# Channel products two units ahead across batch boundaries, with a second z array for the last unit of a batch

**Profiler page.** One profiled execution on the slowest core, in us unless ns is written; L12 is line 12 of the kernel. 1 busy time (PEld: TensorE's weight loads), 2 busy tenths in 40 slices (PEclk: granted clock), 3 DMA queues, 4 the chain that ended last, 5 costly groups with the idle time before them and its releaser, 6 DMA issues.

```text
span 422.1 us, 14790 instructions; the slowest of 8 cores (413.9 to 422.1 us)
## 1 busy us (share of the span) xinstructions
PE 360.7 (85%) x6116; PEld 348.7 (83%) x6116; DVE 243.2 (58%) x535; ACT 196.2 (46%) x376; POOL 20.3 (5%) x42
## 2 busy tenths in 40 slices
PE   0000999999998989989999988999988989999996
PEld 0000988999998989989889987999988889999996
DVE  2788647997563519976555429876565412333343
ACT  0010066444445595433437694244437496554561
POOL 0000300000000000000000000000000000000000
PEclk9999999999998999999999999999999999999999
DMA  7999999999999979999999999999996473666525
GB/s 203 323 333 340 314 326 332 323 321 344 279 318 317 309 261 297 339 351 300 326 296 263 331 288 304 331 326 324 333 321 223 127 269 116 236 227 235 209 104 200
DMA packets 17922, 119.47 MB, mean 283 GB/s; under 512 B 2496, under 2 KB 3008, under 8 KB 6976
## 3 DMA queue, kind: packets, MB, share of 16 engines
q1 hardware_dynamic: 13392, 86.01, 66.4%
q0 software_dynamic: 4464, 32.51, 18.9%
HBM read 84.95 MB, written 33.55 MB: 281 GB/s over the span
## 4 chain that ended last, share of the span: by engine, by line
PE 79%; SPq 7%; issue 5%; DMA 4%; DVE 3%; ACT 1%; POOL 1%; DVEq 0%; ACTq 0%; POOLq 0%
PE ps_hw L416 51%; PE ps_c L393 27%; DMA masks_sb<-masks 4%; SPq L286 3%; DVE records L526 2%; SPq L288 2%; ACT z L479 1%; SPq L293 1%; PE ps_stat L355 0%; SPq L294 0%; POOL taps_sb L329 0%; DVE resid L657 0%; DVE z L640 0%; PE ps_stat L370 0%; POOL taps_sb L326 0%
## 5 line engine op out<-in xcount | busy, mean ns | idle before, releaser
L416 PE MATMUL ps_hw<-m_hw,z 128*64 128x112 f32 (+1 forms) x3212 | 241.4, 266 | 9.2 <-issue 8.7
L416 PEld LDWEIGHTS ps_hw<-m_hw,z 128*64 128x64 f32 (+1 forms) x3212 | 224.3, 153 | 15.5 <-issue 10.8
L479 ACT ACTIVATE z<-ps_c 64x448 f32<-64x448 f32 (+1 forms) x310 | 157.1, 507 | 156.2 <-PE ps_c L393 152.3
L657 DVE TENSOR_TENSOR resid<-ps_hw,resid 128x496 f32<-128x496 f32 (+2 forms) x160 | 99.2, 620 | 147.3 <-PE ps_hw L416 145.4
L393 PE MATMUL ps_c<-mc_full,x_ring 115*64 115x96 f32 x2816 | 142.4, 247 | 6.9 <-issue 3.7
L393 PEld LDWEIGHTS ps_c<-mc_full,x_ring 115*64 115x64 f32 x2816 | 129.9, 137 | 11.7 <-issue 10.4
L526 DVE BATCH_NORM_STATS2 records<-x_ring 128x6 f32<-128x512 f32 (+1 forms) x192 | 113.8, 636 | 11.0 <-DMA x_ring<-x 10.8
L347 POOL DMA_DIRECT2D out<-resid x31 | 16.7, 537 | 346.4 <-DVE resid L661 346.4
L355 PE MATMUL ps_stat<-shares,ones 128*128 128x18 f32 (+1 forms) x16 | 3.3, 290 | 29.8 <-DVE shares L568 29.8
L355 PEld LDWEIGHTS ps_stat<-shares,ones 128*128 128x128 f32 x16 | 2.8, 222 | 30.3 <-issue 29.8
L424 PE MATMUL ps_hw<-ones 128*128 128x128 f32 x64 | 10.5, 341 | 10.8 <-DVE records L526 10.8
(11 more groups left out here) (27 smaller groups left out, 23.9 us busy)
## 6 DMA issues: line engine op xcount, KB each, us to landing
resid<-resid_in SPq DMA_DIRECT2D x32, 1024.0 KB, 15.6
out<-resid POOLq DMA_DIRECT2D x31, 1024.0 KB, 11.6
x_ring<-x SPq DMA_DIRECT2D x18, 1408.0 KB, 12.9
x_ring<-x SPq DMA_DIRECT2D x6, 896.0 KB, 11.0
x_ring<-x SPq DMA_DIRECT2D x8, 640.0 KB, 20.0
x_extra<-extra SPq DMA_DIRECT2D x4, 1200.0 KB, 19.1
x_ring<-x SPq DMA_DIRECT2D x6, 768.0 KB, 18.6
x_ring<-x SPq DMA_DIRECT2D x8, 512.0 KB, 17.4
```

The costliest lines, as they stand in the source:

```text
L416: mm = nc.tensor.matmul(ps_hw[g % BANKS_HW][at:at + step, i * OWN:i * OWN + N1], z[:, FIRST[j] + i, at:at + step], m_hw[:, (n + 1) % 2, :] ...
L479: ins = nc.scalar.activation(to[:, :, q, :], src[q * 64:q * 64 + 64, 0:n * CO].rearrange("p (n c) -> p n c", c=CO), ACT.Copy)
L657: ins = nc.vector.tensor_tensor(r, src[:, 0:size], r, ALU.add)
```

**Old kernel.**

| what | value |
|---|---|
| time, median of 3 runs | 422.1 us (420.74 to 422.47) |
| the profiled execution: span of its slowest core | 422.1 us |
| spans of the other cores | 413.9 to 420.0 us |
| TensorE matmul busy | 360.7 us (85%) |
| VectorE busy | 243.2 us (58%) |
| ScalarE busy | 196.2 us (46%) |
| chain that ended last | TensorE 79%, issue 5% |
| TensorE waits for the first statistics | 29.8 us and 10.8 us |
| TensorE waits put down to issue (row/column and channel products) | 8.7 us in 7, 3.7 us in 4 |
| TensorE waits for ScalarE's `z` | 1.6 us in 3 |
| busy share of the DMA engines, 178.4 to 189.5 us | 0.98 |

**Reference program.**

```python
def _gn(v, G=32, eps=1e-5):
    g = v.reshape(B_, H_, W_, G, C_ // G)
    m = jnp.mean(g, axis=(1, 2, 4), keepdims=True)
    s = jnp.var(g, axis=(1, 2, 4), keepdims=True)
    return ((g - m) / jnp.sqrt(s + eps)).reshape(v.shape)

def _L0_conv_ref(x, h):              # inverse 8-tap wavelet step, periodic
    out = x
    for axis in range(1, x.ndim):    # height, width, channels
        s, w = jnp.split(out, 2, axis=axis)
        out = _recon_axis(s, w, h0, h1, axis)   # upsample by 2, filter with h0 and h1, add
    return out

x = x + _L0_conv_ref(_gn(x), L0_conv_h)
```

**Modification.** The channel products of the unit two further on now follow the row/column products of every unit, across batches too: unit 6 of batch b has those of unit 0 of batch b+1 behind it, and unit 7 those of unit 1. ScalarE copies strip 7 twice, into `z_wrap` and then into `z`, before the bank counts as free; strip 0 is copied from `z` into `z_wrap`, shifted (`keep_first`), and `stash` and `put_kept` are gone. Unit 7's row/column products read `z_wrap`. The sum of moments moves to before range 0 of unit 6, the channel matrix to before range 3 of unit 6, and the square root for the next batch comes after all `put_range` of the batch in ScalarE's order. The split loads of two ring slots (`load_front`) are gone. Row/column products in halves of 64 columns are used from unit 5 of batch 2 on, and elsewhere for ranges 3 and 4 (before: unit 6 of batch 2, all of batch 3, ranges 3 and 4 elsewhere, and range 2 of unit 7).

```diff
--- before.py
+++ after.py
@@ -61,13 +61,12 @@
 SHIFT_UNITS = UNITS // 2
 SHIFT_AT = 3
 SUMS_UNIT = UNITS - 2
-SUMS_RANGE = 2
+SUMS_RANGE = 0
 STATS = [(0, 1), (2, 3), (4,), (5,), (6,), (7,), (), ()]
 RS = 4
 ALL = B * UNITS
-FRONT = (RING % UNITS, RING % UNITS + 1)
-FRONT_RANGES = 3
-FRONT_PIECES = 3
+MATRIX_RANGE = 3
+DENSE_FROM = (B - 2, UNITS - 3)
 BEHIND = ((), (), (), (0,), (1, 2, 3, 4))
 BANKS_C, BANKS_HW = 3, 4
 assert TILES == sum(WIDTHS) and max(WIDTHS) * OWN + N1 - OWN <= 512 and SHORT == [4, 9] and PT == 22 * P
@@ -169,7 +168,7 @@
 
         z = sb("z", [P, TILES, QUARTERS * CO])
 
-        stash = sb("stash", [P // 2, TILES, QUARTERS * CO])
+        z_wrap = sb("z_wrap", [P, TILES, QUARTERS * CO])
         records = sb("records", [P, NREC, 6])
         taps_sb = sb("taps_sb", [P, TAPS, NCOEF])
         h_sb = sb("h_sb", [P, TAPS])
@@ -208,14 +207,13 @@
         ones_ready = sem("ones_ready")
         x_loaded = [sem(f"x_loaded{s}") for s in range(RING)]
         part_loaded = {(v, piece): sem(f"part_loaded{v}_{piece}") for v in PART for piece in PART[v]}
-        front_loaded = {u: sem(f"front_loaded{u}") for u in FRONT}
         extra_loaded = sem("extra_loaded")
         extra_used = sem("extra_used")
         resid_loaded = [sem(f"resid_loaded{s}") for s in range(RS)]
         stored = [sem(f"stored{s}") for s in range(RS)]
         last_stored = sem("last_stored")
         c_done = sem("c_done")
-        stashed = sem("stashed")
+        wrap_ready = sem("wrap_ready")
         z_ready = sem("z_ready")
         z_first = sem("z_first")
         hw_done = sem("hw_done")
@@ -232,17 +230,23 @@
 
 
         def c_count(b, k, j):
-            return (b * STRIPS + (0 if k < 2 else k)) * RANGES + (2 * j + k if k < 2 else j) + 1
+            if b == 0 and k < 2:
+                return 2 * j + k + 1
+            return (b * STRIPS + k) * RANGES + j + 1
 
         def z_count(b, k, j):
 
             if (b, k) == (0, 0):
                 return j + 1
-            return c_count(b, k, j) + (b - 1) * RANGES
+            return c_count(b, k, j) - RANGES
 
         def unit_of(g):
             b, r = divmod(g, STRIPS * RANGES)
-            return (b, r % 2, r // 2) if r < 2 * RANGES else (b, *divmod(r, RANGES))
+            return (0, r % 2, r // 2) if b == 0 and r < 2 * RANGES else (b, *divmod(r, RANGES))
+
+        def wrap_count(b, j):
+
+            return (2 * b + 1) * RANGES + j + 1
 
         def hw_count(b, n, j):
             return (b * STRIPS + n) * RANGES + j + 1
@@ -255,15 +259,7 @@
                 if v >= RING:
 
                     sp.wait_ge(c_done, c_count(*divmod(v - RING, UNITS), RANGES - 1))
-                at = PRODUCT0[FRONT_RANGES] * P if v >= RING and v % UNITS in FRONT else 0
-                sp.dma_start(x_ring[v % RING][:, at:], x[v // UNITS, v % UNITS, :, at:]).then_inc(x_loaded[v % RING], 16)
-
-            def load_front(v):
-
-                sp.wait_ge(c_done, c_count(*divmod(v - RING, UNITS), FRONT_RANGES - 1))
-                at = PRODUCT0[FRONT_RANGES] * P
-                sp.dma_start(x_ring[v % RING][:, 0:at], x[v // UNITS, v % UNITS, :, 0:at]
-                             ).then_inc(front_loaded[v % UNITS], 16)
+                sp.dma_start(x_ring[v % RING][:, :], x[v // UNITS, v % UNITS]).then_inc(x_loaded[v % RING], 16)
 
             def load_extra(b):
                 if b >= 1:
@@ -303,9 +299,6 @@
                 if u == 0 and b + 1 < B:
                     load_extra(b + 1)
                 if v + RING < ALL:
-                    if u == 0:
-                        for w in range(2):
-                            load_front(v + RING + w)
                     load_x(v + RING)
                 if v >= 3 and v - 3 + RS < ALL:
                     load_resid(v - 3 + RS)
@@ -374,8 +367,6 @@
 
                 v = b * UNITS + k
                 if j == 0:
-                    if b and k in FRONT:
-                        pe.wait_ge(front_loaded[k], 16 * b)
                     pe.wait_ge(x_loaded[v % RING], 16 * (v // RING + 1))
                     if k == 0:
                         pe.wait_ge(mc_ready, b + 1)
@@ -397,15 +388,18 @@
 
             def in_halves(b, n, j):
 
-                return b + 1 == B or (b, n) == (B - 2, STRIPS - 2) or j >= (2 if n + 1 == STRIPS else 3)
+                return (b, n) >= DENSE_FROM or j >= 3
 
             def rows_columns(b, n, j):
 
                 if (b, n) == (0, 0):
                     pe.wait_ge(z_ready, z_count(0, 0, j))
                     pe.wait_ge(z_first, j + 1)
+                elif n + 1 == STRIPS:
+                    pe.wait_ge(wrap_ready, wrap_count(b, j))
                 else:
                     pe.wait_ge(z_ready, z_count(b, n + 1, j))
+                strips = z_wrap if n + 1 == STRIPS else z
                 g = hw_count(b, n, j) - 1
                 if g >= BANKS_HW:
 
@@ -414,7 +408,7 @@
                 for i in range(WIDTHS[j]):
                     for at in range(0, P, step):
                         mm = nc.tensor.matmul(ps_hw[g % BANKS_HW][at:at + step, i * OWN:i * OWN + N1],
-                                              z[:, FIRST[j] + i, at:at + step], m_hw[:, (n + 1) % 2, :],
+                                              strips[:, FIRST[j] + i, at:at + step], m_hw[:, (n + 1) % 2, :],
                                               start=i == 0, stop=i == WIDTHS[j] - 1, skip_group_check=True)
                 mm.then_inc(hw_done, 1)
 
@@ -445,19 +439,16 @@
                     for j in range(RANGES):
                         if n == SUMS_UNIT and j == SUMS_RANGE and b + 1 < B:
                             moment_sums(b + 1)
+                        if n == SUMS_UNIT and j == MATRIX_RANGE and b + 1 < B:
+                            channel_matrix(b + 1)
                         if (b, n) != (0, 0):
                             rows_columns(b, n, j)
-                        if n + 1 == STRIPS and b + 1 < B:
-
-                            if j == 0:
-                                channel_matrix(b + 1)
-                            for r in ((), (0,), (1,), (2,), (3, 4))[j]:
-                                for k in range(2):
-                                    channels(b + 1, k, r)
-                        if n + 2 < STRIPS:
+                        ahead = b * STRIPS + n + 2
+                        if ahead < ALL:
 
                             for r in (j,) if b + 1 == B else BEHIND[j]:
-                                channels(b, n + 2, r)
+                                channels(*divmod(ahead, STRIPS), r)
+
         @block.scalar
         def _(act):
             act.wait_ge(gmask_loaded, 16)
@@ -471,46 +462,40 @@
                 if k >= 2:
                     act.wait_ge(hw_done, hw_count(b, k - 2, j))
                 elif b:
-                    act.wait_ge(hw_done, hw_count(b - 1, STRIPS - 1, j))
+                    act.wait_ge(hw_done, hw_count(b - 1, STRIPS - 2, j))
                 src = ps_c[(c_count(b, k, j) - 1) % BANKS_C]
                 a, n = k % 2 * 64, WIDTHS[j] * 2
-                to = z[a:a + 64, FIRST[j]:FIRST[j] + WIDTHS[j], :].rearrange("p t (r q c) -> p (t r) q c", r=2, q=2)
-                for q in range(2):
-                    ins = nc.scalar.activation(to[:, :, q, :], src[q * 64:q * 64 + 64, 0:n * CO].rearrange(
-                        "p (n c) -> p n c", c=CO), ACT.Copy)
-                ins.then_inc(z_ready, 1)
+                for of, done in ((z_wrap, wrap_ready), (z, z_ready)) if k + 1 == STRIPS else ((z, z_ready),):
+                    to = of[a:a + 64, FIRST[j]:FIRST[j] + WIDTHS[j], :].rearrange("p t (r q c) -> p (t r) q c", r=2, q=2)
+                    for q in range(2):
+                        ins = nc.scalar.activation(to[:, :, q, :], src[q * 64:q * 64 + 64, 0:n * CO].rearrange(
+                            "p (n c) -> p n c", c=CO), ACT.Copy)
+                    ins.then_inc(done, 1)
 
             def keep_first(b, j):
+
                 act.wait_ge(z_ready, z_count(b, 0, j))
-                t0, t1 = FIRST[j], FIRST[j] + WIDTHS[j]
-                nc.scalar.activation(stash[:, t0:t1, :].rearrange("p t c -> p (t c)"),
-                                     z[0:64, t0:t1, :].rearrange("p t c -> p (t c)"), ACT.Copy).then_inc(stashed, 1)
-
-            def put_kept(b, j):
-
-                act.wait_ge(stashed, b * RANGES + j + 1)
-                act.wait_ge(hw_done, hw_count(b, STRIPS - 2, j))
+                if b:
+                    act.wait_ge(hw_done, hw_count(b - 1, STRIPS - 1, j))
                 t0, t1, c = FIRST[j], FIRST[j] + WIDTHS[j], (QUARTERS - 1) * CO
-                nc.scalar.activation(z[0:64, t0:t1, 0:c], stash[:, t0:t1, CO:], ACT.Copy)
-                nc.scalar.activation(z[0:64, t0:t1, c:], stash[:, t0:t1, 0:CO], ACT.Copy).then_inc(z_ready, 1)
+                nc.scalar.activation(z_wrap[0:64, t0:t1, 0:c], z[0:64, t0:t1, CO:], ACT.Copy)
```

(22 more changed lines are left out.)

**Forecast.** TensorE's work plus its waits in program order was taken to set the end: +10 us of boundary waits, -1.1 for halves, about +9, less 2 to 3 of issue waits, gave 422.1 + 6.4 = 428.5 us, range 422.5 to 433.

**After the run.** The kernel now needs 1.7% more time.

The changed kernel took 430.0 us (median of 4 runs, 426.81 to 433.35) beside 421.7 us for the kernel before: a ratio of 1.017, 95% interval 1.0119 to 1.022. It is slower, by 1.2 to 2.2%.

The account below looks back on a forecast made before the run.

Parts of the forecast that it names:

- The kernel is TensorE's program order plus its waits, and the old boundary had no wait for ScalarE to give back: Whole kernel: TensorE's work plus waits in program order sets the end; little to gain at boundaries between batches.
- The second copy makes range 4 of the channel products wait 1.0 us for its bank: Batch boundary: copies take 10.4 us instead of 5.2; bank free near 226.1, wanted at about 225.2, a 1.0 us wait.
- The root behind the copies makes the matrix 2.0 us late, 2.9 us at the third boundary: Unit 6: square root follows copies ending near 232.1; matrix comes near 233.7 to 234, TensorE wants it at 231.9.
- The three boundaries lose 10 us: Bank and matrix waits together: 3.0 us at each of two boundaries, 3.9 at the third, 10 us on TensorE's order.
- Halves instead of whole tiles save 22 x 0.05 = 1.1 us: Row/column products: 64-column halves 0.19 us a tile, whole 0.24; gained for 34 tiles, lost for 12, saving 1.1 us.
- Issue waits, pauses for which the profile names no cause, shrink by 2 to 3 us, inside the new waits: TensorE's issue waits: some 2 to 3 us of them can pass inside the new waits, lowering the +9 us sum.
- strongest way to the other side: Boundary: issue pauses already give ScalarE time for copies and root, issue waits shrink: 419 us; over 0.5% faster given 0.13.

**Why the prediction was right, and which of its terms were off.**

The main cause: ScalarE copies the last strip of a batch twice, and both the release of the PSUM bank and the square root of the next batch's matrix stand behind those copies. TensorE's fixed order then waits, on the slowest core, 1.0 to 1.3 us for a bank and 1.8 to 2.3 us for the matrix at each of three boundaries between batches. Without the second copy the changed kernel took 422.6 us beside 422.69 us of the kernel before; with the copies all kept but made from `z` behind the first ones, and the root among them, it took 424.02 us (ratio 1.0022); as the diff has it, 430.0 us beside 421.7 us (ratio 1.017). Some 1 us and 2 us of the loss may be left in those two, by the mean spans of the cores.

1. **The kernel is TensorE's program order plus its waits, and the old boundary had no wait for ScalarE to give back.** Held, but for small ones: 1.55 us of bank waits over the whole kernel before, as a mean of the cores, of which the run without the second copy kept 1.0 us. The new arrangement of the channel products alone (the run without the second copy) gave ratio 1.0021, interval 0.9982 to 1.006: no gain that could be measured.
2. **The second copy makes range 4 of the channel products wait 1.0 us for its bank.** Held, 1.34 us at the first two boundaries. The copies ran as read off the kernel before: 10.4 us for the strip (225.81 to 236.24). Of the missing 0.3 us, 0.2 us was a slip: in the trace before, range 4 began at 225.0 (its 0.88 us ended at 225.9), not at 225.2. The Trainium skill's page "ScalarE: Activation LUTs", section "What ACT_TABLE_LOAD costs", gives an activation with immediate operands as 186 ns + 0.833 ns for each element of a partition; for 448 elements that is an estimate of 0.56 us, and the trace agrees, with 1.08 us for two.
3. **The root behind the copies makes the matrix 2.0 us late, 2.9 us at the third boundary.** Held in kind: 1.79 us at the second boundary, 2.33 us at the third, on the slowest core; as a mean of eight cores all waits for the matrix grew by 5.0 us where 6.9 us were forecast. With the root moved ahead of the last range's copies the wait was 0.85 us and the kernel took 426.91 us beside 422.69 us.
4. **The three boundaries lose 10 us.** Too much by a fifth: bank and matrix waits together grew by 2.85 + 4.96 = 7.8 us, mean of the cores. Most of the miss is the matrix: 1.8 us instead of 2.0, and at the third boundary 2.3 us or less, down to none on one core.
5. **Halves instead of whole tiles save 22 x 0.05 = 1.1 us.** Mis-sized: in one view of the changed kernel the same 20 tiles take 4.70 us whole (unit 6, batch 1) and 4.05 us in halves (unit 6, batch 2), 0.03 us a tile, so 0.7 us. The forecast had divided the 1.15 us of one range in halves by its 6 tiles; at full clock ranges in halves took 1.15 to 1.4 us. The run with the halves alone in the kernel before, ratio 0.9989 (0.9948 to 1.0029), is too blunt to show either figure.
6. **Issue waits, pauses for which the profile names no cause, shrink by 2 to 3 us, inside the new waits.** The mean of the cores fell by 1.7 us, from 8.5 to 6.75 (the 12.4 us that the forecast put at the boundaries were all of one core's, over the whole kernel). That they pass inside the new waits was only argued, and the traces speak against it as the whole reason: with shorter new waits, as without the second copy or with the copies moved, the issue waits were shorter still, 5.85 and 5.2 us.
7. **What the sum left out: TensorE's granted clock.** After the matrix wait of 1.79 us the granted clock read 0.53 for some 3 us, close to its lower level of 1.2 GHz, and 12 half products took 2.51 us instead of the 1.37 us that they took at 1.00 with the root moved ahead. Over 8 us behind the matrix such a fall shows as 0.79, so 0.21 x 8 = 1.7 us of full speed lost. The changed kernel had such a fall behind the matrix wait at 11 of its 24 matrix products (8 cores, 3 boundaries), and at 14 of 24 in its other traced execution; the kernel before had none, nor had the runs with the root moved, the copies moved or the second copy left out. The Trainium skill's page "TensorE: Matmul & The Clock Gate", Part 1, says that "the default state is throttled, and activity releases the throttle"; the trace agrees as far as it goes, as the falls come right behind idle time. The 11 falls cost 11 x 1.7 / 8 = 2.3 us a core. The kernel before had falls of its own, 11 of its 12 behind issue pauses; such falls were fewer after (6). In all, the clock was at half speed for 41.0 us before and 61.4 us after, summed over the cores, so the net is (61.4 - 41.0) / 2 / 8 = 1.3 us a core.

The account by means of the cores: 7.8 - 1.7 + 1.3 - 0.7 = 6.7 us of the 7.9 us by which the mean span grew. The other 1.2 us are about what two further waits grew by in the same traces: that for the first statistics, from 30.0 to 30.8 us, ahead of anything the change moves, and those for VectorE's adds to the residual, from 0.3 to 0.8 us. So part of the closeness of the forecast, +6.4 us beside +8.3 us of the medians, is luck: a sum of waits 2 us too large stood against a clock term that was left out.

The forecast's strongest way to the other side, that the copies and the root cost nothing and the boundary gets smoother, is in part what the kernel does once the copies stand elsewhere, except that it then ends level with the kernel before or slightly above, not below it.

The second copy put alone into the kernel before costs about half of the loss (426.39 beside 422.36 us, ratio 1.0107; the changed kernel beside the same runs had 1.0228). There it mainly delays the bank: the matrix is asked for three ranges later, and its wait was 0.26 us in the trace of the slowest core. The other half needs both the copy and the matrix's new place at three ranges into unit 6: the new order without the copy had ratio 1.0021, and the changed kernel with only the root moved ahead kept 1.0101, about what the copy alone costs.

**What to carry to other kernels.**

An engine that is busy 46% of the time can still set the end, by the order of its queue: look for what stands behind an added instruction, here a bank's release and a 0.2 us square root that a fixed program order is about to ask for. Put work whose result is needed a unit later (the copy in `z_wrap` is read in unit 7, that in `z` in unit 6) behind the work that frees a buffer or feeds a chain, and read it from SBUF instead of holding the bank for it. Price a new wait of TensorE with what it may do to the clock after it, not by its length alone.

**What the runs showed of the hardware that was not expected.**

Waits of almost equal length differ in what follows. Behind matrix waits of 0.85 us (root moved) and 1.33 us (copies moved) the next 12 half products took 1.37 us at granted clock 1.00; behind 1.79 us they took 2.51 us at 0.53. Length alone does not settle it. With the copies moved, three of the 24 matrix waits were of 1.9 us and had no fall behind them either; in the changed kernel, where 9 of the 19 waits of 1.79 us or more had one, TensorE had in most cases also stood still 1.0 to 1.3 us for the bank some 7 us earlier, and no run separates the two. And in the kernel before, of two issue pauses inside a unit, 1.54 us at 244.4 had no fall behind it and 1.53 us at 260.4 had, and there the unit's first 64 row/column records took 7.47 us instead of 5.95 us:

```profile
244.41 1.54 issue
245.95 0.80 PE ps_hw L416 x12
246.75 2.82 PE ps_c L393 x64
...
260.40 1.53 issue
261.93 0.61 PE ps_c L393 x6
262.54 3.49 PE ps_hw L416 x16
```

The wait at the matrix comes at the same place of every batch, and still only about half of them drew a fall; which half is not explained by these runs.

The issue pauses themselves, for which the profile names no cause, come with the loading of instructions. The kernel's page has a queue for these beside the data:

```profile
q8 instruction: 50, 0.82, 0.8%
```

Each transfer of this queue behind the start is 16 KB, and one lands about every 8 us on a core. Of the kernel before, on its eight cores, all 64 issue pauses of TensorE between 55 us and the end ended 0.7 to 1.6 us after such a landing, and so did all 51 of the changed kernel (0.7 to 1.6 us), where only 2 in 10 moments chosen evenly over the run lie that close behind one. Above, 243.5 to 244.4 us and 259.5 to 260.6 us were such transfers. So the pauses look like TensorE out of instructions until the next block is in; no run changed the loading to show it, and why some blocks cost a pause and most do not stays open.
